# One head in four writes its probabilities as bytes; its pairs are transposed as 16-bit words and set apart by GpSimd

### Which function is being tuned?

```python
x = x + xattn(_layernorm(x), ctx_2048, Wq, bq, Wkv, bkv, Wp, bp)
x = x + ffn(_layernorm(x), w_gating, w_linear)

# xattn, H = 16 heads, hd = 32
q = (x @ Wq + bq).reshape(1, B * N, H, hd)
kv = (cond @ Wkv + bkv).reshape(1, -1, 2, H, hd)
k, v = (kv[:, :, 0], kv[:, :, 1])
...
q = _fq_sym(q, axis=-1)
k = _fq_sym(k, axis=-1)
v = _fq_sym(v, axis=2)
attn = jnp.einsum('bhqd,bhkd->bhqk', q, k)
attn = jax.nn.softmax(attn.astype(jnp.float32), axis=-1)
attn = _fq_unsigned(attn, axis=-1)    # round(attn / s), clip to 0..255, times s = max / 255
out = jnp.einsum('bhqk,bhkd->bhqd', attn, v)
...
return out @ Wp + bp
```

### What was edited?

The first head of each group of four (`T % 4 == 0`) writes its probabilities as bytes, with the bytes of key r and key r + 128 of each block of 256 keys side by side. Its tile is then 128 x 1024 halfwords, and the DMA transposes it into a buffer of its own, of two. GpSimd copies the two bytes of every word to two places of `probT`, with a cast from 8 to 16 bits, 128 x 2048 elements for each of the 64 heads concerned. TensorE waits for that copy in place of the DMA. The other three heads of a group stay as they were. GpSimd's other work in a tile of queries is put in a new order around the four copies.

```diff
--- before.py
+++ after.py
@@ -49,6 +49,8 @@
 GROUPS_KEPT = 3
 PBUF = 4
 HB = H // 2
+KEYS = T
+PAIRED = (0,)
 ROUND = 12582912.0
 PROB_UNIT = float(2 ** 24)
 LN255 = math.log(255.0)
@@ -477,6 +479,7 @@
         sem = lambda name: ctx.enter_context(nc.semaphore(name))
         prob = sb("prob", [P, PBUF, T], U16)
         probT = sb("probT", [P, GROUPS_KEPT, GROUP, NT, P], FP16)
+        wordsT = sb("wordsT", [P, 2, NT // 2, P], U16)
         q3T = sb("q3T", [P, H, P], BF16)
         Wp = sb("Wp", [P, DC, D], FP32)
         bp = sb("bp", [P, D], FP32)
@@ -506,6 +509,13 @@
         s_least, s_bias = sem("row_least"), sem("bias_ready")
         s_exp = sem("exp_written")
         s_probT = [sem(f"prob_transposed{i}") for i in range(PBUF)]
+        s_split = sem("pairs_split")
+        bytes_out = prob[:, :, :].rearrange("p b k -> p (b k)").bitcast(U8).rearrange(
+            "p (b h c r e) -> p b h c e r", b=PBUF, h=2, r=P, e=2)
+        halves_out = probT[:, :, :, :, :].rearrange("p g j k q -> p (g j k q)").bitcast(U16).rearrange(
+            "p (g j c e q) -> p g j c e q", g=GROUPS_KEPT, j=GROUP, e=2, q=P)
+        word_bytes = wordsT[:, :, :, :].rearrange("p b c q -> p (b c q)").bitcast(U8).rearrange(
+            "p (b c q e) -> p b c e q", b=2, q=P, e=2)
         s_qrep, s_qT, s_q3T = sem("q_repeated"), sem("q_transposed_in_psum"), sem("q_transposed")
         s_pv, s_attn = sem("pv_in_psum"), sem("attn_copied")
         s_total, s_rtotal, s_rsum = sem("softmax_sums"), sem("softmax_recips"), sem("recips_spread")
@@ -531,6 +541,14 @@
 
             return 2 if 4 * T % RING == 5 else 1
 
+        def paired(T):
+
+            return T % GROUP in PAIRED
+
+        def pair_number(T):
+
+            return T // GROUP * len(PAIRED) + T % GROUP
+
         def scored(T, u):
 
             return 4 * T + u + 1
@@ -551,8 +569,13 @@
                     t, h = T // H, T % H
                     G, j = T // GROUP, T % GROUP
                     sp.wait_ge(s_exp, 2 * T + 2)
-                    wait(sp, s_pv, G - GROUPS_KEPT + 1)
-                    sp.dma_start_transpose(probT[:, G % GROUPS_KEPT, j, :, :], probh[:, j, :]).then_inc(s_probT[j], 16)
+                    if paired(T):
+                        i = pair_number(T)
+                        wait(sp, s_split, i - 1)
+                        sp.dma_start_transpose(wordsT[:, i % 2, :, :], prob[:, j, 0:KEYS // 2]).then_inc(s_probT[j], 16)
+                    else:
+                        wait(sp, s_pv, G - GROUPS_KEPT + 1)
+                        sp.dma_start_transpose(probT[:, G % GROUPS_KEPT, j, :, :], probh[:, j, :]).then_inc(s_probT[j], 16)
                     if h == 13 and t > 0:
                         sp.wait_ge(s_x1, t)
                         sp.dma_start(xres[:, :], x2[t * P:(t + 1) * P, :]).then_inc(s_xres, 16)
@@ -600,19 +623,34 @@
                     pool.dma_start(wgd_flat[n, :, :], w_out[:, 0:WG]).then_inc(s_wout, 16)
                     pool.dma_start(wld_flat[n, :, :], w_out[:, WG:WC]).then_inc(s_wout, 16)
 
+                def split(G):
+
+                    for j in PAIRED:
+                        i = pair_number(GROUP * G + j)
+                        pool.wait_ge(s_probT[j], 16 * (G + 1))
+                        if j == 0:
+                            wait(pool, s_pv, G - GROUPS_KEPT + 1)
+                        nc.gpsimd.tensor_copy(halves_out[:, G % GROUPS_KEPT, j, :, :, :], word_bytes[:, i % 2, :, :, :]).then_inc(s_split, 1)
+
                 pool.wait_ge(s_bp, 16)
+                load_weights(0)
                 for t in range(NT):
-                    load_weights(2 * t)
+                    if t > 0:
+                        spread(t - 1)
                     if t + 1 < NT:
                         pool.wait_ge(s_qT, 2 * t + 2)
                         q_repeat(t + 1)
-                    if t > 0:
-                        spread(t - 1)
+                    split(NG * t)
                     round_weights(2 * t)
                     load_weights(2 * t + 1)
+                    split(NG * t + 1)
+                    round_weights(2 * t + 1)
+                    if t + 1 < NT:
+                        load_weights(2 * t + 2)
+                    split(NG * t + 2)
                     if t > 0:
                         store(t - 1)
-                    round_weights(2 * t + 1)
+                    split(NG * t + 3)
                 spread(NT - 1)
                 store(NT - 1)
                 pool.wait_ge(s_x1out, 16 * NT)
@@ -625,7 +663,10 @@
                     g = G % NG
                     if c == 0:
                         for j in range(GROUP):
-                            pe.wait_ge(s_probT[j], 16 * (G + 1))
+                            if paired(GROUP * G + j):
+                                pe.wait_ge(s_split, pair_number(GROUP * G + j) + 1)
+                            else:
+                                pe.wait_ge(s_probT[j], 16 * (G + 1))
                     for kb in range(4 * c, 4 * c + 4):
                         for j in range(GROUP):
                             last = nc.tensor.matmul(pm[j * HD:(j + 1) * HD, 0:P],
@@ -831,7 +872,12 @@
                             wait(act, s_rtotal, t - 1)
                     n = first_exp(T)
                     u, n = (0, n) if half == 0 else (n, 4 - n)
-                    nc.scalar.activation(prob[:, T % PBUF, u * BANK:(u + n) * BANK], banks(T, u, n), ACT.Exp,
+                    if paired(T):
+                        out = bytes_out[:, T % PBUF, 0, 2 * u:2 * (u + n), :, :]
+                        src = banks(T, u, n).rearrange("p (c e r) -> p c e r", e=2, r=P)
+                    else:
+                        out, src = prob[:, T % PBUF, u * BANK:(u + n) * BANK], banks(T, u, n)
+                    nc.scalar.activation(out, src, ACT.Exp,
                                          bias=bias[:, T % PBUF:T % PBUF + 1], scale=stats[:, t, 0, h:h + 1],
                                          accum_out=halves[:, t % 2, h, half:half + 1]).then_inc(s_exp, 1)
 
```

### What did one profiled run look like?

How to read it: one execution, slowest core, us unless ns; L and a number is a source line. 1 busy time by engine, 2 the same in 40 slices (tenths; PEclk the granted TensorE clock), 3 DMA queues, 4 the chain that set the end, 5 groups by cost and what they waited for, 6 DMA issues and landing times. The chain is left out here.

```text
span 1312.6 us, 19771 instructions
## 1 busy us (share of the span) xinstructions
PE 1058.0 (81%) x6851; PEld 427.2 (33%) x6868; DVE 1071.2 (82%) x1932; ACT 859.7 (65%) x1449; POOL 599.0 (46%) x429
## 2 busy tenths in 40 slices
PE   8999977787777877788778876877777864699997
PEld 3444422233232332233233332323323222344443
DVE  4889988888888899888988888898888882667776
ACT  1121007877877777777777776777777772688886
POOL 1221616538475474846649475473766544000000
PEclk9999985565666657565565656556665675799999
DMA  8666218999999999999999999999999994800001
GB/s 256 129 153 147 77 48 164 182 183 182 191 181 170 176 192 175 174 184 185 185 178 179 190 183 170 171 179 179 180 182 185 168 198 78 320 1 33 33 0 64
DMA packets 596498, 203.67 MB, mean 155 GB/s; under 512 B 569264, under 2 KB 576432, under 8 KB 596400
## 3 DMA queue, kind: packets, MB, share of 16 engines
q1 hardware_dynamic: 587456, 177.51, 72.4%
q0 software_dynamic: 7936, 23.08, 6.6%
q10 hardware_dynamic: 1008, 1.84, 0.4%
HBM read 45.09 MB, written 14.68 MB: 46 GB/s over the span
## 5 line engine op out<-in xcount | busy, mean ns | idle before, releaser
L834 ACT ACTIVATE prob<-scores,bias,stats 128x1024 uint16<-128x1024 f32 (+2 forms) x512 | 612.2, 1200 | 219.2 <-DVE bias L784 218.4
L671 PE MATMUL scores<-k3T,q3T 96*128 96x512 bf16 x1024 | 466.6, 567 | 198.1 <-ACT prob L834 193.7
L773 DVE TENSOR_REDUCE least<-scores 128x1 f32<-128x1024 f32 (+1 forms) x256 | 291.6, 1139 | 6.5 <-PE scores L671 3.2
L780 DVE TENSOR_REDUCE least<-scores 128x1 f32<-128x512 f32 x256 | 176.5, 689 | 95.3 <-PE scores L671 93.0
L671 PEld LDWEIGHTS scores<-k3T,q3T 96*128 96x128 bf16 x1024 | 83.6, 113 | 477.8 <-ACT prob L834 431.8
L770 DVE TENSOR_REDUCE least<-scores 128x1 f32<-128x512 f32 (+1 forms) x256 | 194.1, 758 | 9.3 <-PE scores L671 8.7
L588 POOL TENSOR_SCALAR w_sig<-w_in 128x768 f32<-128x768 f32 x32 | 89.0, 2780 | 114.5 <-DMA x_scratch<-x 60.3
L631 PE MATMUL misc<-probT,vint 128*32 128x128 f16 x4096 | 130.5, 306 | 6.6 <-DMA probT<-prob 5.8
L631 PEld LDWEIGHTS misc<-probT,vint 128*32 128x32 f16 x4096 | 97.2, 137 | 105.6 <-issue 95.3
L784 DVE CUSTOM_DVE_ANT_0 moved<-least,stats 128x3 f32<-128x3 f32 x256 | 109.3, 427 | 9.0
L576 POOL DMA_DIRECT2D x_scratch<-x x16 | 8.7, 547 | 209.9 <-DVE x L754 194.0
(11 more groups left out here) (107 smaller groups left out, 1330.3 us busy)
## 6 DMA issues: line engine op xcount, KB each, us to landing
w_in<-in_L_ffn_w_gating_dram POOLq DMA_DIRECT2D x32, 256.0 KB, 5.9
x_in<-in_x_dram SPq DMA_DIRECT2D x16, 256.0 KB, 2.7
cols<-in_x_columns_dram SPq DMA_DIRECT2D x4, 1024.0 KB, 5.3
xres<-in_x_dram SPq DMA_DIRECT2D x16, 256.0 KB, 3.6
w_in<-in_L_ffn_w_linear_dram POOLq DMA_DIRECT2D x32, 128.0 KB, 6.3
probT<-prob SPq DMA_TRANSPOSE x256, 4.8
wg_scratch<-w_out POOLq DMA_DIRECT2D x32, 128.0 KB, 2.3
x_scratch<-x POOLq DMA_DIRECT2D x16, 256.0 KB, 4.5
```

Source lines behind the costliest of these rows:

```text
L671: nc.tensor.matmul(banks(T, u, 1), q3T[0:PARTS * HD, h, :], k3T[0:PARTS * HD, h, u * BANK:(u + 1) * BANK], start=True, stop=True).then_inc ...
L773: nc.vector.tensor_reduce(least[:, T % 2, 1:2], banks(T, n, 3 - n), axis=AX_X, op=ALU.max, negate=True).then_inc(s_least, 1)
L780: nc.vector.tensor_reduce(least[:, T % 2, 2:3], banks(T, 3, 1), axis=AX_X, op=ALU.max, negate=True).then_inc(s_least, 1)
L834: nc.scalar.activation(prob[:, T % PBUF, u * BANK:(u + n) * BANK], banks(T, u, n), ACT.Exp, bias=bias[:, T % PBUF:T % PBUF + 1], scale=sta ...
```

### How long did it take before?

| | |
|---|---|
| median of 3 runs | 1320.31 us (1314.19 to 1324.82) |
| the profiled execution, its own time | 1314.74 us |
| its span in the trace | 1312.6 us |
| attention, from 217 to 1080 us of the span | 863 us, or 54 us for a tile of queries and 3.4 us for a head |
| busy in that stretch: VectorE | 748.20 us |
| TensorE, matmuls | 675.99 us |
| ScalarE | 652.74 us |
| GpSimd | 516.08 us |
| granted TensorE clock there | 0.60 of full speed |
| mean busy share of the 16 DMA engines there | 1.01 |
| rounding one piece of weights on GpSimd, first operation's start to the last one's end | 598.27 to 611.78 us |

### Did it help?

Slower: a run takes 2.3% more time than it did.

The changed kernel takes 1348.49 us (median of 4 runs, 1344.76 to 1352.88) against 1317.25 us for the kernel before (4 runs). The ratio is 1.0231, with a 95% interval of 1.0171 to 1.0292: slower by 31 us. The interval leaves no doubt of a loss, but not whether it is over 2%. The profiled execution took 1347.49 us, with a span of 1345.4 us. The forecast was 1324 us, with a range of 1300 to 1375 us.

The account below looks back on a forecast made before the run. The prediction took a ring of ScalarE, VectorE and TensorE, VectorE fullest, to bound the attention. Fewer transposed bytes and ScalarE's writes counted 0 us, waits at the third copy and the bias 4: 1320 + 4 = 1324 us, range 1300 to 1375.

Parts of the forecast that it names:

- the ring that sets the pace of the attention: Attention: ScalarE waits for VectorE's bias, VectorE for TensorE's last scores, TensorE for the exponentials; VectorE fullest, 748 of 863 us.
- a slow cast: GpSimd's copy at the tensor_scalar's rate, 5.7 us each: time could pass 1500 us; slower by over 1% had chance 0.36.
- a GpSimd with too much to do: GpSimd's round in the attention growing past 54 us: 68 us with copies of 5.7 us, 59 us with 3.5 us.
- A time within 1% of before: Whole kernel: chance 0.47, against 0.17 for faster and 0.36 for slower by over 1%.
- the cost of 4 us: Attention: TensorE's waits for the third copy plus VectorE's bias, 3 to 5 us in all, added to 1320 us.
- an eighth fewer bytes in the transposes: Attention's DMA transposes: an eighth off the transposed bytes, counted as 0 us since no wait of the ring ends there.
- The gain of up to 20 us: Rival: crowded DMA engines hold the ring up unseen, giving 1300 us; faster by over 1% had chance 0.17.
- the cost of one copy: GpSimd's copy of 2048 elements for each of 64 heads: 2.0 us each, 126 us in all.
- GpSimd's round: GpSimd's in-order work in one tile of queries: roundings, issues, copies, spreading, store and weight waits, 53 of 54 us.
- the third copy of each tile: Ends near 51 us, about when TensorE wants it at head 15: 0.2 us of waiting in each of 16 tiles.
- A round of 59 us: GpSimd's round if each copy takes 3.5 us; the forecast put the time at about 1390 us.
- nearly as much: VectorE's bias, already 428 ns on average, to add nearly as much as TensorE's 0.2 us in each of 16 tiles.

### Why the time rose by 31 us, and where the forecast of 1324 us fell short

**The main cause.** GpSimd's 64 casts of 1.90 us hold VectorE's bias instruction, which reads two tensors in SBUF (the three minima and the row's constants) and sits on the ring that sets the pace of the attention. The instruction rose from 109.3 to 148.3 us in all; the casts held it for 48.1 us, and the holds by other GpSimd work fell from 52.5 to 43.6 us. Four measurements carry it. Put beside the new order of GpSimd's work alone, a cast whose result nobody reads took the kernel from 1316.33 to 1351.66 us, and that instruction from 127.8 to 163.1 us: 35.3 us each. With the cast cut to an eighth (the rest of it left out), and the bytes, the pairs and the order kept, the kernel took 1307.61 us. With the same work in eight casts it took 1329.66 us. With a bias made by two instructions that each read one tensor in SBUF the change costs 1.7 us (1313.67 against 1311.98 us) instead of 31, and none of the 512 instructions took over 0.22 us.

The Trainium skill says the same in "SBUF — State Buffer", section "Who interferes with whom": a VectorE instruction with two SBUF inputs contends with a GpSimd instruction that reads SBUF, because its second input comes through an interface that the two share, and the later one waits for the whole of the other. The trace agrees for the cast: 1.77 us for the bias instruction that started 0.13 us into a cast, ending with it. For GpSimd's tensor_scalar the trace agrees in part only, as told in the last section.

**The number and the range.** The measured 1348.49 us lies in the stated range of 1300 to 1375 us by luck. Nothing in the forecast led up to it: its ways to a slower kernel were a slow cast and a GpSimd with too much to do, and neither happened. A time within 1% of before was held likeliest, and the cost of 4 us was 31.

**Right: what bounds the stage.** The forecast named a ring of ScalarE, VectorE and TensorE with VectorE fullest. The stage of 890.9 us grew by 33.8 us when VectorE's busy time grew by 40.0 us.

**Right: the transposed bytes are worth nearly nothing.** The forecast counted an eighth fewer bytes in the transposes as 0 us. The DMA share of the stage went from 1.00 to 0.84 and the kernel became slower. Without the full cast, bytes and pairs are worth 8.7 us over the new order alone (1307.61 against 1316.33 us), in which the holds also differ, by 3 us. The DMA share near 1 was no bound; the waits said so and were right. The gain of up to 20 us, which the forecast allowed for if the DMA engines did hold the ring up, didn't come.

**Right: the cost of one copy.** The forecast took 2.0 us for the copy by the rate of an existing one; 1.90 us were measured. It allowed for 5.7 us if the cast ran at the rate of a tensor_scalar; it doesn't.

**Wrong: GpSimd's round as nearly full.** The forecast summed GpSimd's work for a tile of queries to 53 of 54 us and expected TensorE to wait for the third copy of each tile, 0.2 us in each. TensorE shows no wait for a cast, and GpSimd idled 118.0 us in the attention waiting for VectorE's softmax sums, some 8 us a tile. The sum took 5 us for each store and each load of weights; 2.6 and 4.0 us were waited, and the tile itself grew to 57.8 us. (A round of 59 us would by the forecast's own way of counting have come to 1400 us, 5 us in each of 16 tiles, and not 1390.)

**Wrong, and the step that failed: what the copy does to VectorE's bias instruction.** The forecast saw that this instruction already averages 428 ns, and gave it "nearly as much" as 16 waits of 0.2 us, so about 3 us or less. It grew by 39.0 us. The forecast never asked why an operation on 128x3 elements, 0.22 us at the median, averages twice that. The answer was in the trace before: 67 of 256 were held by GpSimd, for 52.5 us, and of the 12 that began during one of GpSimd's copies between 250 and 1050 us, 11 took 1.5 to 3.1 us. With that an estimate was at hand. A cast of 1.9 us meets an instruction that comes every 3.5 us in about half of the cases, and holds it for half its length on average: 64 times 1.9 / 3.5 times 0.95 us is 33 us. It is an estimate made afterwards, and it leaves out that the other holds move.

**The new order.** By itself it is worth nothing that can be measured (1316.33 us, 0.9958 to 1.0003 of before). It does move the holds: an addition after the spreading of the sums had held the bias 19 us and holds it no more (11 of those 13 bias instructions had begun during a copy in front of it), while the copy of the next queries now holds it 10 us and the additions in the rounding of the weights went from 26 to 58 us.

### What carries over to other kernels?

Look at shortest, median and longest time of the small instructions on the path that sets the pace. A mean of twice the median comes from a few long ones, and what ended at the same moment on another engine can be looked up for each; here it was GpSimd. Before giving GpSimd more work, ask which VectorE instructions read two tensors in SBUF. If one is on the path, try a form that reads one: an accumulating tensor_scalar in place of the two-tensor reduction was never held in 512 cases. Test it, since a plain copy that reads one tensor was held for up to 2.66 us. Cutting the GpSimd work in short pieces helped in part (1329.66 us, 19 us less than with the whole cast). And a DMA share near 1 says little if, as here, no wait ends on a transfer.

### What was unexpected of the hardware?

- A GpSimd instruction need not hold VectorE for its whole length. In the kernel after, between 250 and 1050 us, 26 bias instructions started during the tensor_tensor that adds into w_in, 1.80 us long, and all 26 were held to its end. But GpSimd's tensor_scalar of 128x768, 2.1 to 2.8 us long, holds only at its start: every bias instruction that started in its first 0.6 us (17 in the whole kernel before, 7 in the kernel after) ended 0.83 or 0.84 us after the tensor_scalar's start, and those that started later (52 before, 47 after) took 0.22 us. One of them, in the kernel before:

```profile
317.27 2.78 POOL L588 TENSOR_SCALAR w_sig<-w_in 128x768 f32<-128x768 f32 x1 [2.78 <-DMA w_in<-in_L_ffn_w_linear_dram]
317.29 0.82 DVE L784 CUSTOM_DVE_ANT_0 moved<-least,stats 128x3 f32<-128x3 f32 x1
```

  Both GpSimd instructions read SBUF, so what the Trainium skill states holds for the whole of the tensor_tensor and for the first 0.83 us of the tensor_scalar; why, no run here shows.
- A hold can outlast the instruction in which it began. In the rounding of the weights, where GpSimd's instructions lie 0.08 us apart, a hold ended inside or with one instruction. Where they follow one another without a gap, VectorE may not get in between them: 11 bias instructions of the kernel before began during a copy on GpSimd and ran on to the end of the addition behind it. The longest of them:

```profile
815.23 1.48 POOL L564 COPY qrep<-qint 128x1536 bf16<-128x1536 bf16 x1
815.36 3.15 DVE L784 CUSTOM_DVE_ANT_0 moved<-least,stats 128x3 f32<-128x3 f32 x1
816.64 0.61 POOL L570 COPY rsum<-rtotal 128x512 f32<-128x512 f32 x1
817.21 1.26 POOL L572 TENSOR_TENSOR xres<-xres,bp 128x512 f32<-128x512 f32 x1
```

- A hold can begin before the cast's record does. The kernel after, GpSimd:

```profile
298.52 0.55 POOL L605 DMA_DIRECT2D w_in<-in_L_ffn_w_gating_dram  x1
299.06 0.55 POOL L606 DMA_DIRECT2D w_in<-in_L_ffn_w_linear_dram  x1
299.60 1.91 POOL L633 CAST probT<-wordsT 128x2048 uint16<-128x2048 uint8 x1
```

and VectorE:

```profile
298.20 0.68 DVE L821 TENSOR_REDUCE least<-scores 128x1 f32<-128x512 f32 x1
298.91 2.62 DVE L825 CUSTOM_DVE_ANT_0 moved<-least,stats 128x3 f32<-128x3 f32 x1
301.46 0.08 DVE L825 DVE_READ_ACCUMULATOR2_ANT bias<- 128x1 f32 x1
```

  The bias instruction starts 0.69 us before the cast, while GpSimd issues DMAs, and ends with the cast: 2.62 us for a cast of 1.91. Nine tiles of queries between 250 and 1050 us show 2.61 or 2.62 us at this place. One that started as early, at 650.97 us, took 0.22 us; there VectorE's next copy, of 128x2, was held to the end of the cast. With the cast cut to an eighth or made in eight pieces, eight bias instructions started 0.69 us before a cast's record, during the DMA issues, and took only 0.32 to 0.33 us. That GpSimd takes what the two share for the cast while the issue in front of it is still under way fits, but no run tested it.
- Holds move with the phase. The full cast makes 45 us more of holds by casts than the cast cut to an eighth, and 21 us less of others (65 to 44 us), since a held VectorE meets GpSimd's next instructions at other moments. With the new order alone the trace shows 18.5 us more of the bias instruction and the median time is no longer. So the parts of such a sum can't be added, and that the idle cast added 35.3 us to both the time and the instruction is partly chance.
